# A graph network on one core: attention loops of 24 groups in another step order, one pair of output banks, and two node blocks in flight

## What was changed

`UNROLL = 24` replaces the 6 in all loops of `attention`: 24 groups straight, 7 passes of 24, 10 straight. `out_ps` becomes one tensor over two banks, one for the messages and one for the weights of four tiles; `out_bank` fills both for four tiles, and `add_bank` adds the four. DVE reads four row offsets at a time, ahead of each bank, and waits on `decayed` only in the first. The order of steps on PE, DVE and ACT and `PERIOD` are new; `carry_decay` is the old head of DVE's body. `q_fill` no longer waits for its table's drain where the order of the ring implies it (`two_ahead`). In `nodes_one` the replicas, pairs, y, x1 and qkv exist twice and x four times, `y_ps` twice, `qkv_ps` twice instead of four times; sums, transposes and W1, W2 of block s + 2 are issued between the steps of block s, and the loop has four blocks. The other stages are not touched.

```diff
+                def body(s):
+                    b, b4 = s.turn(2), s.turn(4)
+                    wait_alone(sp, halved, 2 * (s.g - 1), passed)
+                    rows = nodes_of(s)
                     for r in range(REPLICAS):
-                        sp.dma_start(rep[:, r, :], rel_sum[r][rows, :].rearrange("(p j) d -> p (j d)", j=4)
-                                     ).then_inc(in_x, 16)
-
-                node_steps(sp, N, body)
+                        sp.dma_start(rep[:, b, r, :], rel_sum[r][rows, :].rearrange("(p j) d -> p (j d)", j=4)
+                                     ).then_inc(in_x[b4], 16)
+                    sp.dma_start(xb[:, b4], x[rows, :].rearrange("(p j) d -> p j d", j=4)).then_inc(in_x[b4], 16)
+
+                steps(sp, NK, BLOCKS, BLOCKS, TAIL, body)
...
+                def sum_replicas(s):
+                    b, b4 = s.turn(2), s.turn(4)
+                    dve.wait_ge(in_x[b4], s.uses(4) * 16 * (1 + REPLICAS))
+                    nc.vector.tensor_tensor(half_sum[:, 0, :], rep[:, b, 0, :], rep[:, b, 1, :], ALU.add
+                                            ).then_inc(halved, 1)
+                    nc.vector.tensor_tensor(half_sum[:, 1, :], rep[:, b, 2, :], rep[:, b, 3, :], ALU.add
...
+                def body(s):
+                    normed(s)
+                    if s.before(NK - 2):
+                        sum_replicas(s.plus(2))
+                    add_bias(s)
+
+                sum_replicas(Step(0, 0, BLOCKS))
+                sum_replicas(Step(0, 1, BLOCKS))
+                steps(dve, NK, BLOCKS, BLOCKS, TAIL, body)
...
+                def through_qkv(s):
+                    pe.wait_ge(x1_out, s.g + 1)
                     for j in range(4):
-                        wait(pe, qkv_ready, i * 4 - 3 + j)
-                        nc.tensor.matmul(qkv_ps[j][:, 0:3, :], x1_t[:, j, :], wqkv[:], start=True, stop=True
+                        wait(pe, qkv_ready, s.g * 4 + j - 1)
+                        nc.tensor.matmul(qkv_ps[j % 2][:, 0:3, :], x1_t[:, j, :], wqkv[:], start=True, stop=True
                                          ).then_inc(qkv_done, 1)
 
-                node_steps(pe, N, body)
+                def body(s):
+                    turn_x1(s)
+                    if s.before(NK - 2):
+                        turn_pair(s.plus(2))
+                    through_qkv(s)
+                    if s.before(NK - 2):
+                        through_w12(s.plus(2))
+
+                for k in range(2):
+                    turn_pair(Step(0, k, BLOCKS))
+                    through_w12(Step(0, k, BLOCKS))
+                steps(pe, NK, BLOCKS, BLOCKS, TAIL, body)
...
+PERIOD = (("q", 1, 2), ("put", 0, 1), ("pick", 2, 0), ("q", 1, 3), ("put", 0, 2), ("pick", 2, 1), ("q", 2, 0),
+          ("attr", 2, 0), ("put", 0, 3), ("q", 2, 1), ("pick", 2, 2), ("put", 1, 0), ("pick", 2, 3), ("attr", 2, 1))
+UNROLL = 24
...
                     u = k // 2
                     pe.wait_ge(q_in[u], (n.g + 1) * 16 * U)
-                    pe.wait_ge(drained, fills.no("pick", n, k) + 1)
+                    assert fills.two_ahead(("pick", k), ("q", k), n)
...
-        out_ps = [ctx.enter_context(nc.psum_tensor(f"out_ps{i}", [P, 2, 2, P], F32)) for i in range(2)]
+        out_ps = ctx.enter_context(nc.psum_tensor("out_ps", [P, 2, S, P], F32))
...
-                def out_pair(c, k, h):
+                def out_bank(c, k):
                     b = c.turn(2)
-                    if h == 0:
-                        pe.wait_ge(msg_ready, c.g * B + k + 1)
-                        pe.wait_ge(drained, fills.no("put", c, k) + 1)
-                    wait(pe, summed, c.g * A + k * S + 2 * h - 2)
-                    for i in range(2):
-                        s = 2 * h + i
+                    pe.wait_ge(msg_ready, c.g * B + k + 1)
+                    pe.wait_ge(drained, fills.no("put", c, k) + 1)
+                    wait(pe, summed, c.g * A + k * S)
+                    for s in range(S):
                         lanes = slice(s * Q + k * H, s * Q + (k + 1) * H)
-                        nc.tensor.matmul(out_ps[h][s * Q:s * Q + H, i, 1, :], weight[:, b, lanes], put[:, k % 2, s, :],
+                        nc.tensor.matmul(out_ps[s * Q:s * Q + H, 1, s, :], weight[:, b, lanes], put[:, k % 2, s, :],
                                          start=True, stop=True)
-                    for i in range(2):
-                        s = 2 * h + i
-                        mm = nc.tensor.matmul(out_ps[h][:, i, 0, :], msg[:, k % 2, s, :], put[:, k % 2, s, :],
+                    for s in range(S):
+                        mm = nc.tensor.matmul(out_ps[:, 0, s, :], msg[:, k % 2, s, :], put[:, k % 2, s, :],
                                               start=True, stop=True)
                     mm.then_inc(out_done, 1)
...
                         q_fill(n, 2)
                     if old:
                         put_fill(c, 1)
-                        out_pair(c, 0, 0)
+                        out_bank(c, 0)
+                    if new:
+                        pick_fill(m, 0)
                     if mid:
+                        keys(n, 1)
                         q_fill(n, 3)
                     if old:
-                        out_pair(c, 0, 1)
-                    if mid:
-                        keys(n, 1)
-                    if new:
-                        pick_fill(m, 0)
-                    if old:
-                        out_pair(c, 1, 0)
-                    if new:
-                        attr_fill(m, 0)
+                        out_bank(c, 1)
+                        put_fill(c, 2)
                     if mid:
                         logits(n, 2)
-                    if old:
-                        out_pair(c, 1, 1)
+                        logits(n, 3)
                     if new:
                         pick_fill(m, 1)
+                        q_fill(m, 0)
+                        attr_fill(m, 0)
+                    if old:
+                        out_bank(c, 2)
                     if mid:
-                        logits(n, 3)
-                    if old:
-                        put_fill(c, 2)
-
-                    if new:
-                        q_fill(m, 0)
+                        gather_ends(n)
                     if old:
                         put_fill(c, 3)
-                        out_pair(c, 2, 0)
-                    if new:
-                        q_fill(m, 1)
-                    if old:
-                        out_pair(c, 2, 1)
-                    if mid:
-                        gather_ends(n)
                     if new:
                         keys(m, 0)
-                        pick_fill(m, 2)
+                        q_fill(m, 1)
                     if mid:
                         spread_carry(n)
+                    if new:
+                        pick_fill(m, 2)
                     if old:
-                        out_pair(c, 3, 0)
-                    if new:
-                        attr_fill(m, 1)
-                    if old:
-                        out_pair(c, 3, 1)
+                        out_bank(c, 3)
                     if mid:
+                        put_fill(n, 0)
                         spread_drop(n)
                     if new:
                         pick_fill(m, 3)
+                        logits(m, 0)
+                        attr_fill(m, 1)
                     if mid:
                         turn_weight(n)
                     if new:
-                        logits(m, 0)
                         logits(m, 1)
-                    if mid:
-                        put_fill(n, 0)
-
-                body(Step(0, -2, 6))
-                body(Step(0, -1, 6))
-                steps(pe, NG, 6, 6, (NG - 6) % 6 + 6, body)
+
+                body(Step(0, -2, UNROLL))
+                body(Step(0, -1, UNROLL))
+                steps(pe, NG, UNROLL, UNROLL, TAIL, body)
...
-                def add_pair(c, start, k, h):
-                    dve.wait_ge(out_done, (c.g * B + k) * 2 + h + 1)
-                    for i in range(2):
-                        j = k * S + 2 * h + i
-                        wait(dve, summed, c.g * A + j)
-                        win = acc[:, :, bass.ds(start[j], P)]
-                        nc.vector.tensor_tensor(win, win, out_ps[h][:, i, :, :], ALU.add).then_inc(summed, 1)
+                def add_bank(c, k):
+                    i = c.turn(6)
+                    start = load_starts(dve, regs, start_row[0:1, i, k * S:(k + 1) * S], LAST)
+                    dve.wait_ge(out_done, c.g * B + k + 1)
+                    if k == 0:
+                        dve.wait_ge(decayed, c.g + 1)
+                    for s in range(S):
+                        wait(dve, summed, c.g * A + k * S + s)
+                        win = acc[:, :, bass.ds(start[s], P)]
+                        nc.vector.tensor_tensor(win, win, out_ps[:, :, s, :], ALU.add).then_inc(summed, 1)
+
+                def carry_decay(c):
+                    i = c.turn(6)
```

(116 more changed lines are left out.)

132 lines of the change are left out of this document (67 added, 65 removed).

## The program it belongs to

```python
# layer 0
relevant = segment_sum(x[src] * edge_weight[:, None], dst)
x = layernorm(x + relevant @ W1 + (relevant * x) @ W2)
# layer 1: 8 heads of 16
q, k, v = x @ Wq + bq, x @ Wk + bk, x @ Wv + bv
e = edge_attr @ We + be
logits = ((q[dst] * k[src]).sum(-1) + (q[dst] * e).sum(-1)) * SCALE
attn = segment_softmax(logits, dst)
x = layernorm(x + segment_sum(attn[..., None] * v[src], dst) @ Wo + bo)
```

## The kernel as it stood

| | |
|---|---|
| median of 3 runs | 12222.86 us (12221.78 to 12226.98) |
| the profiled execution | 12224.57 us, span 12222.9 us |
| PE, DVE, ACT, POOL busy over the span | 7428.0, 5340.0, 2746.4, 8209.7 us |
| mean granted clock of PE | 0.776 |

### Its profile

How to read it: one execution, slowest core, us unless ns; L and a number is a source line. 1 busy time by engine, 2 the same in 40 slices (tenths; PEclk the granted TensorE clock), 3 DMA queues, 4 the chain that set the end, 5 groups by cost and what they waited for, 6 DMA issues and landing times. The chain is left out here.

```text
span 12222.9 us, 225789 instructions
## 1 busy us (share of the span) xinstructions
PE 7428.0 (61%) x51903; PEld 5774.5 (47%) x52306; DVE 5340.0 (44%) x20243; ACT 2746.4 (22%) x5257; POOL 8209.7 (67%) x6569
## 2 busy tenths in 40 slices
PE   1444444444444444444445788888888888888893
PEld 1434333343433334343433566666666666666662
DVE  3333333333333333333334555555555555555567
ACT  1111111111111111111110233333333333333330
POOL 2888888888888888888830666566656666665660
PEclk6666666666666666666655899999999999999995
DMA  9666666666666666666643555555555555555551
GB/s 199 106 106 106 106 107 106 106 106 106 106 106 106 105 107 106 106 106 106 106 97 115 153 156 157 155 157 156 157 156 156 157 156 156 156 157 156 157 156 43
DMA packets 2183253, 1565.16 MB, mean 128 GB/s; under 512 B 705332, under 2 KB 1965942, under 8 KB 2182260
## 3 DMA queue, kind: packets, MB, share of 16 engines
q0 software_dynamic: 628992, 668.10, 33.0%
q1 hardware_dynamic: 1553397, 886.72, 25.8%
HBM read 1269.40 MB, written 284.45 MB: 127 GB/s over the span
## 5 line engine op out<-in xcount | busy, mean ns | idle before, releaser
L502 POOL DMA_INDIRECT rel_sum<-sums,row x3224 | 5003.3, 1552 | 1210.2 <-issue 622.7
L995 POOL DMA_INDIRECT kv<-kv_rows,src_idx x3232 | 3127.6, 968 | 1995.4 <-DVE msg L1246 1044.1
L458 PE MATMUL coef_ps<-same,spread 128*128 128x128 f32 x6448 | 1633.9, 437 | 3575.5 <-DVE spread L431 3001.9
L458 PEld LDWEIGHTS coef_ps<-same,spread 128*128 128x128 f32 x6448 | 1423.2, 325 | 3752.8 <-DVE spread L431 3159.9
L1258 DVE TENSOR_TENSOR acc<-acc,out_ps 128x256 f32 x3232 | 1356.5, 420 | 1003.8 <-PE out_ps L1099 761.5
L445 DVE TENSOR_TENSOR row<-moved,src_col 128x8 int32<-128x8 f32 x403 | 69.4, 172 | 3786.4 <-DMA rel_sum<-sums,row 3786.3
L431 DVE TENSOR_SCALAR spread<-iota_n,rel_col,w_col 128x128 f32<-128x128 f32 x3224 | 1211.2, 380 | 0.0
L427 DVE SCALAR_TENSOR_TENSOR same<-src_bc,src_col,later 128x128 f32<-128x128 f32 x3224 | 1117.1, 346 | 178.9 <-DVE row L445 161.6
L1099 PE MATMUL out_ps<-put,msg 128*128 128x128 f32 x6464 | 1177.6, 306 | 0.0
L486 ACT ACTIVATE sums<-sum_ps 128x512 f32<-128x512 f32 x806 | 437.6, 595 | 2889.3 <-DMA rel_sum<-sums,row 2888.0
L1038 PE MATMUL ring_ps<-pick,q_win 128*128 128x128 f32 x6464 | 943.1, 291 | 194.5 <-issue 188.3
(11 more groups left out here) (179 smaller groups left out, 6949.1 us busy)
## 6 DMA issues: line engine op xcount, KB each, us to landing
q_win<-q_rows SPq DMA_DIRECT2D x3232, 64.0 KB
src_bc<-src_flat SPq DMA_DIRECT2D x403, 512.0 KB, 4.1
x_win<-in_x SPq DMA_DIRECT2D x3224, 64.0 KB
attr<-in_edge_attr SPq DMA_DIRECT2D x805, 128.0 KB
kv<-kv_rows,src_idx POOLq DMA_INDIRECT x3232
mark<-marks SPq DMA_DIRECT2D x808, 64.0 KB
rel_sum<-sums,row POOLq DMA_INDIRECT x3224, 3.3
rep<-rel_sum SPq DMA_DIRECT2D x100, 256.0 KB, 4.4
```

The costliest lines, as they stand in the source:

```text
L458: last = nc.tensor.matmul(coef_ps[k][:, i, :], spread[:, b, j, :], same[:, b, j, :], start=True, stop=True)
L502: pool.indirect_dma_start(out=rel_sum[r], out_offset=bass.IndirectOffsetOnAxis(ap=row[:, b, j:j + 1], axis=0), in_=sums[:, b, j, :], in_of ...
L995: pool.indirect_dma_start(out=kv[:, slot, j, :], out_offset=None, in_=kv_rows, in_offset=bass.IndirectOffsetOnAxis(ap=src_idx[:, i, u * U ...
```

## Timing with the edit

Change in run time: -9.2%.

The changed kernel takes 11098.7 us (median of 8 runs, 11093.8 to 11104.9), the kernel before 12224.1 beside it: a ratio of 0.9079 [0.9069, 0.9089]. The forecast of 11181 was 82 us, 0.7%, too high.

A forecast was written before the change was run, and what follows sets the result against it. PE, with the loop edges, was taken to set attention's time, POOL and SP close below; the node stage was one long chain. 12222.9 - 864 (attention) - 178 (node stage) = 11181 us; range 11040 to 11480.

The forecast's parts named there:

- I take 15 us for each of the 6: Attention loops of 24 groups: each of the 6 remaining loop edges costs 15 us, bounds 11 and 25.
- The removed edges: Attention loops of 24 groups instead of 6: 24 edges of 11.0 us go, -265 us.
- What sets a group then: POOL becomes the slowest by a little: Attention group after the change: PE 20.1, POOL 20.5, SP about 19.8 us; 20.65 taken for the group.
- PE's stream of 20.1: PE's own work in an attention group: 21.7 us less 1.57 from four tiles' outputs in one bank pair.
- The bank pair and the new order: Attention outputs: four tiles a bank pair save PE 1.57 us a group; the new step order removes the 1.62 us `gather_ends` wait.
- rival A: PE in attention waits or narrow matmuls don't combine: 11510 us, or 11310 with the narrow matmuls alone; chance 0.22.
- covers of 2.8 to 4.4 us: PE work placed between output banks in attention, to hide the 2.6 us until the bank is free again.
- rival C: Single bank pair puts PE and DVE in turns, 2.6 us bare at each bank: 13160 us, slower; chance 0.04.
- Offsets by four: DVE's row-offset loads in attention, four at a time at 0.5 us each: gives nothing by itself, as DVE isn't the bound.
- Node blocks: First node stage, two blocks in flight: a block falls from 20.48 to 12.8 us, -178 us in all.
- the two circles of 14.1 and 10.8: Node block's chain of dependent steps: 14.1 us at the lower clock, 10.8 with PE twice as quick; 12.8 taken.
- better than that: POOL at 20.1 us a group, loop edges of 11, node stage at the high clock: 11000 us; chance 0.09.

## Afterwards

### Why the prediction was right, and where its steps were not

**The sum held, with errors of one sign.** Attention came out 76 us below the forecast and the node stage 12 below. With an edge at 3.8 us, as in the run with loops of 6, the six would cost 23 instead of 90 us, which is 67 of the 76; the other 9 lie in the group, (4165 - 23) / 201 = 20.6 us where 20.65 was forecast.

**"I take 15 us for each of the 6" failed.** That was the mis-sized term: 3.8 (loops of 6 in the changed kernel), below the lower bound of 11. I priced an edge by PE's loss; where SP sets the pace, PE makes its stop good, and 2.7 of the 3.8 us are SP's own stop. The removed edges were priced rightly, -263 for -265, but from a place of the code where they cost most: with the loop moved by 128 instructions they would be worth some 24 x 7.5 = 180, an estimate from that run's 3.5 us an edge.

**"What sets a group then: POOL becomes the slowest by a little" failed.** SP was given 19.8 and named third; it is first. For the kernel before, the 19.8 was nearly right: the instructions on its queue last 15.6 us a group and 4.4 more lie between them, waits and edges taken out, so 20.0. In the changed kernel they last 16.2, with 4.5 between them, and that is the 20.6 to 20.7. I had let a queue's time stand still while everything around it moved faster. The number survived by luck, as SP at 20.6 and POOL at 20.4 both lie at my 20.65.

**PE's stream of 20.1 was too large**; measured 19.5. The base of 21.7 came from the groups in the loop, 23.39; from the 23.14 of those outside it it would have been 21.4. The bank pair gave 0.4 more than I had put down. In this kernel neither shows, as PE isn't the bound.

**The bank pair and the new order held.** Narrow matmuls combine at 0.33 us for four, against rival A; all four banks are covered, 12 us bare in 180 groups; the wait at `gather_ends` and the low clock behind it are gone. That the order is what makes the bank pair safe was argued from covers of 2.8 to 4.4 us. The run with the old order shows it, dearer than I had expected by the clock; but what lies bare there is `ends` behind the adds, not the bank itself, so rival C's own price (2.6 us at each bank) was not met in any run.

**Offsets by four are worth nothing**, as forecast; a load of four lasts 0.34 us, under the 0.5 taken.

**Node blocks.** 12.4 us for the forecast 12.8, and the clock at its lower level for 132 of 297 us. That is the middle between the two circles of 14.1 and 10.8, so the reasoning held and 12.8 was chosen a little too high. What I didn't see is that the stage's new code moves the loop behind it in PE's stream. In the changed kernel this can't be told from the other parts; in the kernel before it was 105 us.

**The rival "better than that"** (11000) stood closer than A (11310 and 11510): the changed kernel is at 11099, the run with the index transfers on ACT at 11038.

### What to carry to other kernels

When the time of a group falls by a fifth, add up every queue's time a group anew, the issuing of small transfers included, and look at which data PE waits for afterwards: it names the queue. Here the next step is three tiny transfers on an idle queue (11038 us); behind it POOL's 20.4 us of gathers, then PE's 19.5. A change from two buffers to one wants its order proven by the work between permission and need, as the same buffers cost 640 us of attention in one order and gave 2.0 us of PE a group in another; and the price of a loop's edge belongs to its kernel and doesn't carry over.

### What the runs showed of the hardware, not expected

A loop's edge on PE has one stop of 3.1 to 4.0 us in the mean or two (4.3 and 2.3), by where the loop lies in PE's code: 128 idle instructions ahead of it made 12220 into 12114 us. SP's queue stops at its own edge: 3.05 us in the changed kernel with loops of 6, 5.4 in the kernel before, where 0.34 is usual. Ahead of any test of a small change in PE's code, 1% may be this.

DVE's read of four registers lasts 0.34 us, of one 0.32, of sixteen 1.10.

Issues on SP's queue cost more in the changed kernel, by a few long ones. The median of an issue of `q_win` (64 KB) is 0.333 us in both kernels, but the mean went from 0.342 to 0.381. Between 7000 and 10700 us 178 of 2844 issues last over 0.4 us, with a mean of 1.04; in the kernel before it is 24 of 2310. 16 issues a group cost 0.6 us more by this, enough to make SP the bound. The DMA share, which rose from 0.58 to 0.71, is not shown to be the cause: the kernel before with its PE code moved has 103 long ones of 2368 and a mean of 0.371 at a share of 0.59. What makes them long stays open.
